# Scan over chunks: the tail behind the reciprocal as multiply-and-add by halves of the heads, v awaited half by half

## The diff under test

Behind the reciprocal, v is written as (x * s_r - r) * rate + ((x * s_a - a) + sum_a) * s_eta, where x is kh, a is x times the squared weights (sum_a is their mean over the 16 values), and the s values are one column for each half of the heads. Each operation works on one half with these columns as scalar operands. The factor 1/16 of that mean moves into a third copy of the weights, so the first operation of the step writes three products in place of two, and the factor 16 moves into the copy of eta. TensorE's blocks that add v to kh wait for the first half, run four blocks, wait for the second half, and run four more; v's semaphore counts two a chunk. All other users of v wait for both.

```diff
--- before.py
+++ after.py
@@ -1114,16 +1114,15 @@
     B = 2 * C
     V = carve(S["work"], ATT + [
         ("q_k", (2, 4 * B)), ("kq_bd", (2, 2 * B)), ("k_back", (2, 2 * B)), ("products", (2, 4 * B)),
-        ("state", (2 * DK,)), ("one_a", (2, 2 * DK)), ("terms", (2, 5 * (DK + 1))),
-        ("sums", (2, 6)), ("rho", (2,)), ("by_rho", (2, 6)), ("root", (2,)), ("rate", (2,)),
-        ("u", (2, DK)), ("w", (2, DK)), ("xx", (2, 2 * DK)), ("e", (2, DK)), ("f", (2, DK)), ("y", (2, DK)),
+        ("state", (2 * DK,)), ("one_a", (2, 3 * DK)), ("terms", (2, 6 * (DK + 1))),
+        ("sums", (2, 6)), ("rho", (2,)), ("by_rho", (2, 3)), ("root", (2,)), ("rate", (2,)),
+        ("from_a", (2, DK)), ("from_r", (2, DK)), ("scaled_a", (2, DK)),
         ("v", (2, 2 * DK)), ("zero", (2 * DK,)), ("gate", (NT, D))])
     S["gate"] = V["gate"]
     kt, qt, r, eta = (V[n] for n in ("kt", "qt", "r", "eta"))
     halves = lambda t: t.rearrange("p (f n) -> p f n", f=2)
-    terms = V["terms"].rearrange("p f (g e) -> p f g e", g=5)
-    one_a = V["one_a"].rearrange("p f (g e) -> p f g e", g=2)
-    xx = V["xx"].rearrange("p f (g e) -> p f g e", g=2)
+    terms = V["terms"].rearrange("p f (g e) -> p f g e", g=6)
+    one_a = V["one_a"].rearrange("p f (g e) -> p f g e", g=3)
     state, kq_bd, v = (V[n] for n in ("state", "kq_bd", "v"))
 
     q_k = V["q_k"].rearrange("p u (f n) -> p u f n", f=2)
@@ -1153,7 +1152,7 @@
             w = d["ln_w"]
             for f in range(2):
 
-                sp.dma_start(one_a[:, f, 1, :], w[f * HH:(f + 1) * HH, :].unsqueeze(1).broadcast_to([HH, C, DK])
+                sp.dma_start(one_a[:, f, 0, :], w[f * HH:(f + 1) * HH, :].unsqueeze(1).broadcast_to([HH, C, DK])
                              ).then_inc(a_in, 16)
 
             for part, loaded in ((slice(0, CT), r_first), (slice(CT, NC), r_rest)):
@@ -1226,7 +1225,7 @@
         @block.scalar
         def _(act):
             act.wait_ge(a_in, 32)
-            act.activation(one_a[:, :, 0, :], one_a[:, :, 1, :], ACT.Square).then_inc(setup, 1)
+            act.activation(one_a[:, :, 1, :], one_a[:, :, 0, :], ACT.Square).then_inc(setup, 1)
 
             def prepared(i, u):
 
@@ -1269,9 +1268,9 @@
         def _(pe):
             at = lambda n: pe.to_reg(n) if later(n) else n
 
-            def blocks(out, lhs, rhs, start, stop):
-
-                for f in range(2):
+            def blocks(out, lhs, rhs, start, stop, parts=(0, 1)):
+
+                for f in parts:
                     for b in range(0, P, B):
                         q = slice(b, b + B)
                         mm = pe.matmul(out[q, f], lhs[q, f], rhs[q, f],
@@ -1303,22 +1302,25 @@
 
             def finish(i, u):
 
-                done = at(i + 1)
+                done, both = at(i + 1), at(i * 2 + 2)
                 pe.wait_ge(zeroed, 1)
-                pe.wait_ge(v_ready, done)
+                pe.wait_ge(v_ready, both)
                 pe.wait_ge(kq_ready, done)
                 blocks(halves(ps_o[u][:, 0:2 * DK]), halves(kq_bd[:, u]), halves(v[:, u]),
                        False, True).then_inc(o_ps, 1)
 
             def body(i, u):
-                now, both = at(i), at(i * 2)
+                now, one, both = at(i), at(i * 2 - 1), at(i * 2)
                 pe.wait_ge(zeroed, 1)
-                pe.wait_ge(v_ready, now)
                 pe.wait_ge(products_ready, now)
                 last = halves(v[:, 1 - u])
-
-                blocks(halves(ps_kh[u][:, 0:2 * DK]), products[:, 1 - u, :, B:2 * B], last,
-                       False, True).then_inc(kh_ps, 1)
+                kh, turned = halves(ps_kh[u][:, 0:2 * DK]), products[:, 1 - u, :, B:2 * B]
+
+                pe.wait_ge(v_ready, one)
+                blocks(kh, turned, last, False, True, (0,))
+                pe.wait_ge(zeroed, 1)
+                pe.wait_ge(v_ready, both)
+                blocks(kh, turned, last, False, True, (1,)).then_inc(kh_ps, 1)
                 pe.wait_ge(zeroed, 1)
                 pe.wait_ge(k_back_ready, both)
                 blocks(halves(ps_s[:, 0:2 * DK]), k_back(1 - u), last, False, False).then_inc(s_ps, 1)
@@ -1355,14 +1357,13 @@
             dve.memset(V["zero"], 0.0).then_inc(zeroed, 1)
             dve.memset(V["terms"], 0.0).then_inc(step, 1)
             dve.wait_ge(step, 1)
-            dve.memset(terms[:, :, 3, DK:DK + 1], float(DK) * EPS).then_inc(step, 1)
+            dve.memset(terms[:, :, 4, DK:DK + 1], float(DK) * EPS).then_inc(step, 1)
             dve.wait_ge(setup, 1)
-            dve.tensor_scalar(one_a[:, :, 1, :], one_a[:, :, 0, :], float(DK), None, ALU.mult).then_inc(step, 1)
-            dve.wait_ge(step, 3)
+            dve.tensor_scalar(one_a[:, :, 2, :], one_a[:, :, 1, :], 1.0 / DK, None, ALU.mult).then_inc(step, 1)
             dve.memset(one_a[:, :, 0, :], 1.0).then_inc(step, 1)
             dve.wait_ge(step, 4)
             dve.wait_ge(r_first, 16 * HH)
-            base, OPS = 4, 14
+            base, OPS = 4, 13
 
             def turn_k(i, u):
 
@@ -1380,44 +1381,43 @@
                 eta_i = eta[:, bass.ds(i, 1), :].rearrange("p a f -> p (a f)")
                 r_i = chunk(r, i)
                 x_ps = halves(ps_kh[u][:, 0:2 * DK])
-                x = terms[:, :, 0, 0:DK]
-                sums, rho, by_rho, u_, w = V["sums"], V["rho"], V["by_rho"], V["u"], V["w"]
-                dve.tensor_copy(sums[:, :, 5], eta_i).then_inc(step, 1)
+                x, a = terms[:, :, 0, 0:DK], terms[:, :, 1, 0:DK]
+                sums, rho, by_rho = V["sums"], V["rho"], V["by_rho"]
+                from_a, from_r, scaled_a, rate = V["from_a"], V["from_r"], V["scaled_a"], V["rate"]
+                dve.tensor_scalar(sums[:, :, 5], eta_i, float(DK), None, ALU.mult).then_inc(step, 1)
                 dve.wait_ge(kh_ps, i + 1)
-                dve.tensor_tensor(terms[:, :, 0:2, 0:DK], x_ps.unsqueeze(2).broadcast_to([P, 2, 2, DK]),
+                dve.tensor_tensor(terms[:, :, 0:3, 0:DK], x_ps.unsqueeze(2).broadcast_to([P, 2, 3, DK]),
                                   one_a, ALU.mult).then_inc(step, 1)
-                dve.tensor_tensor(terms[:, :, 2, 0:DK], x_ps, r_i, ALU.mult).then_inc(step, 1)
+                dve.tensor_tensor(terms[:, :, 3, 0:DK], x_ps, r_i, ALU.mult).then_inc(step, 1)
                 upto(2)
-                dve.tensor_tensor(terms[:, :, 3:5, 0:DK], terms[:, :, 0:2, 0:DK],
+                dve.tensor_tensor(terms[:, :, 4:6, 0:DK], terms[:, :, 0:2, 0:DK],
                                   x.unsqueeze(2).broadcast_to([P, 2, 2, DK]), ALU.mult).then_inc(step, 1)
                 upto(4)
 
-                dve.tensor_reduce(sums[:, :, 0:4], terms[:, :, 1:5, :], AX_X, ALU.add).then_inc(step, 1)
+                dve.tensor_reduce(sums[:, :, 0:4], terms[:, :, 2:6, :], AX_X, ALU.add).then_inc(step, 1)
                 upto(5)
                 dve.reciprocal(rho, sums[:, :, 2]).then_inc(rho_ready, 1)
-                dve.scalar_tensor_tensor(out=u_, in0=f2(sums[:, :, 0]), scalar=1.0 / DK, in1=terms[:, :, 1, 0:DK],
-                                         op0=ALU.mult, op1=ALU.subtract).then_inc(step, 1)
                 dve.wait_ge(rho_ready, i + 1)
 
-                dve.tensor_tensor(by_rho[:, :, 0:5:2], sums[:, :, 1:6:2], rho.unsqueeze(2).broadcast_to([P, 2, 3]),
+                dve.tensor_tensor(by_rho, sums[:, :, 1:6:2], rho.unsqueeze(2).broadcast_to([P, 2, 3]),
                                   ALU.mult).then_inc(step, 1)
-                upto(7)
-                dve.tensor_tensor(by_rho[:, :, 1], by_rho[:, :, 2], by_rho[:, :, 4], ALU.mult).then_inc(step, 1)
-                dve.tensor_tensor(w, u_, f2(by_rho[:, :, 4]), ALU.mult).then_inc(step, 1)
-                upto(8)
-                dve.tensor_tensor(xx, x.unsqueeze(2).broadcast_to([P, 2, 2, DK]),
-                                  by_rho[:, :, 0:2].unsqueeze(3).broadcast_to([P, 2, 2, DK]),
-                                  ALU.mult).then_inc(step, 1)
+                upto(6)
+                for f in range(2):
+                    dve.scalar_tensor_tensor(out=from_a[:, f], in0=x[:, f], scalar=by_rho[:, f, 1:2], in1=a[:, f],
+                                             op0=ALU.mult, op1=ALU.subtract).then_inc(step, 1)
+                    dve.scalar_tensor_tensor(out=from_r[:, f], in0=x[:, f], scalar=by_rho[:, f, 0:1], in1=r_i[:, f],
+                                             op0=ALU.mult, op1=ALU.subtract).then_inc(step, 1)
                 dve.wait_ge(root_ready, i + 1)
-                dve.scalar_tensor_tensor(out=V["rate"], in0=V["root"], scalar=-1.0, in1=eta_i, op0=ALU.mult,
+                dve.scalar_tensor_tensor(out=rate, in0=V["root"], scalar=-1.0, in1=eta_i, op0=ALU.mult,
                                          op1=ALU.mult).then_inc(step, 1)
-                upto(10)
-                dve.tensor_tensor(V["e"], xx[:, :, 0], r_i, ALU.subtract).then_inc(step, 1)
-                dve.tensor_tensor(V["f"], xx[:, :, 1], w, ALU.add).then_inc(step, 1)
-                upto(12)
```

(11 more changed lines are left out.)

## What the kernel has to compute

```python
def step(S, inp):
    qi, ki, vi, ei = inp
    kh = jnp.einsum('bchd,bhde->bche', ki, S)
    target = vi - ki
    mu = jnp.mean(kh, -1, keepdims=True)
    rstd = jax.lax.rsqrt(jnp.var(kh, -1, keepdims=True) + EPS)
    kh_hat = (kh - mu) * rstd
    g = w * kh_hat + b - target
    gw = g * w
    v_new = (gw - jnp.mean(gw, -1, keepdims=True) - kh_hat * jnp.mean(gw * kh_hat, -1, keepdims=True)) * rstd
    A = jnp.einsum('bchd,bshd->bhcs', qi, ki)
    A = jnp.where(tri, A, 0.0) * jnp.transpose(ei, (0, 2, 1))[:, :, None, :]
    qh = jnp.einsum('bchd,bhde->bche', qi, S) - jnp.einsum('bhcs,bshe->bche', A, v_new)
    o = qi + _ln(qh, w, b)
    S = S - jnp.einsum('bchd,bche->bhde', ki * ei[..., None], v_new)
    return (S, o)
```

## Where the time went without the edit

| | before |
|---|---|
| median of 3 runs | 896.0 us |
| span of the profiled execution | 895.8 us |
| VectorE busy in the whole span | 466.2 us (52%) |
| TensorE busy in the whole span | 672.9 us (75%) |
| VectorE busy between 395 and 480 us, within the scan | 73.72 of 85 us |
| TensorE busy there, granted clock | 53.82 of 85 us, 0.50 |
| end of the write of v to the next read of kh | 0.57 us, or 0.78 us in the steps behind the loop's edge |
| VectorE tensor_scalar with two column scalars, 128x256 (line 871) | 0.41 us |
| VectorE copy, 128x256 (line 673) | 425 ns |

### One profiled run, no edit

How to read it: one execution, slowest core, us unless ns; L and a number is a source line. 1 busy time by engine, 2 the same in 40 slices (tenths; PEclk the granted TensorE clock), 3 DMA queues, 4 the chain that set the end, 5 groups by cost and what they waited for, 6 DMA issues and landing times. The chain is left out here.

```text
span 895.8 us, 26519 instructions
## 1 busy us (share of the span) xinstructions
PE 672.9 (75%) x8376; PEld 449.1 (50%) x8377; DVE 466.2 (52%) x2121; ACT 233.5 (26%) x972; POOL 379.0 (42%) x546
## 2 busy tenths in 40 slices
PE   6777999999980983256666666417998999999980
PEld 5454555555540542255555555315665555555540
DVE  4731333333336339288888888896652333333325
ACT  3212232323220441022222222223322323232320
POOL 1453666666640005122222222280165666666640
PEclk9986999999995995555555555557699999999995
DMA  9991222222207211710000000010102222223206
GB/s 306 347 319 54 79 76 75 74 78 66 42 13 241 73 59 40 79 34 21 23 23 23 23 24 23 19 30 12 36 1 63 77 74 71 75 75 71 42 12 234
DMA packets 55427, 69.61 MB, mean 78 GB/s; under 512 B 26294, under 2 KB 47510, under 8 KB 54304
## 3 DMA queue, kind: packets, MB, share of 16 engines
q1 hardware_dynamic: 39216, 37.55, 14.1%
q0 software_dynamic: 12096, 24.95, 10.0%
q10 hardware_dynamic: 4080, 6.69, 2.2%
HBM read 52.35 MB, written 24.90 MB: 86 GB/s over the span
## 5 line engine op out<-in xcount | busy, mean ns | idle before, releaser
L724 PE MATMUL bank<-w_gu,work 128*128 x504 | 199.9, 520 | 2.7 <-ACT work L685 2.5
L1277 PE MATMUL bank<-work 32*32 32x16 f32 x6112 | 126.6, 227 | 83.9 <-issue 42.2
L1277 PEld LDWEIGHTS bank<-work 32*32 32x32 f32 x6112 | 114.3, 152 | 96.3 <-issue 93.9
L616 POOL DMA_INDIRECT res_d<-work x126 | 127.3, 1010 | 74.4 <-issue 50.4
L612 POOL DMA_INDIRECT work<-xln_d,work x126 | 122.6, 973 | 81.3 <-issue 48.7
L724 PEld LDWEIGHTS bank<-w_gu,work 128*128 128x128 f32 x504 | 87.0, 192 | 78.6 <-issue 46.1
L662 DVE TENSOR_TENSOR work<-work,bank 128x192 f32<-128x192 f32 x126 | 44.7, 355 | 153.4 <-ACT work L694 153.4
L694 ACT ACTIVATE work<-bank 128x192 f32<-128x192 f32 x126 | 41.6, 330 | 262.3 <-PE bank L724 262.3
L673 DVE COPY work<-bank 128x256 f32<-128x256 f32 x126 | 53.5, 425 | 92.7 <-PE bank L742 92.7
L1185 POOL TENSOR_TENSOR work<-work,own_head 128x64 f32<-128x64 f32 x64 | 20.5, 321 | 161.1 <-DVE work L1373 148.0
L742 PE MATMUL bank<-w_d,work 64*128 x252 | 87.7, 428 | 0.0
(11 more groups left out here) (217 smaller groups left out, 1086.0 us busy)
## 6 DMA issues: line engine op xcount, KB each, us to landing
w_gu<-w_gu_in SPq DMA_DIRECT2D x3, 3456.0 KB, 26.9
work<-res_d SPq DMA_DIRECT2D x16, 512.0 KB, 7.4
w_d<-w_d_in SPq DMA_DIRECT2D x3, 1152.0 KB, 30.1
xln_d<-work SPq DMA_DIRECT2D x16, 128.0 KB, 2.5
work<-xln_d,work POOLq DMA_INDIRECT x126, 3.2
res_d<-work POOLq DMA_INDIRECT x126, 2.4
w_gu<-w_gu_in ACTq DMA_DIRECT2D x1, 1920.0 KB, 11.6
w_d<-w_d_in SPq DMA_DIRECT2D x3, 576.0 KB, 33.7
```

Source lines behind the costliest of these rows:

```text
L616: pool.indirect_dma_start(S["res_d"], bass.IndirectOffsetOnAxis(ap=put4[:, u:u + 1], axis=0), y[:, u, :], None, bounds_check=last_row, oob ...
L724: mm = pe.matmul(ps_gu[u % 2][:, 0:2 * I], xt[:, u % 2, f * P:(f + 1) * P], S["w_gu"][:, bass.ds(e, 1), f * 2 * I:(f + 1) * 2 * I], start= ...
L1277: mm = pe.matmul(out[q, f], lhs[q, f], rhs[q, f], start=start and f == 0, stop=stop and f == 1, skip_group_check=True, tile_position=(b, b))
```

## A guess before measuring

VectorE's dependent chain was taken to bound the scan. v 0.29 and 0.20 us earlier, less a longer first operation and TensorE's wait, left about 0.20 us a step, taken as 0.17: 64 x 0.17 = 11 us, so 885 us, between 877 and 894.

## Measured

Change in run time: +1.8%.

The changed kernel takes 916.1 us (median of 4 runs, 915.3 to 918.0), the kernel before 895.6 us in the same comparison. The ratio is 1.0184, with a 95% interval of 1.015 to 1.0217: it is slower by 1.5 to 2.2%. The forecast was 885 us, faster.

A forecast was written before the change was run, and what follows sets the result against it.

The forecast's parts named there:

- What bounds the scan: Scan: VectorE's dependent operations set the pace of 3.20 us a chunk; TensorE only answers between v and its product's next read.
- The sum without the columns: Tail behind the reciprocal: v's halves 0.29 and 0.20 us earlier, about 0.20 us a step left, 0.17 on average, 11 us.
- the price of a 16-element operation: New half-size VectorE operations: each occupies 0.08 us before its successor starts and lasts 0.17, with some 0.01 more each.
- The counter-evidence: VectorE's 256-element operation with two column scalars, 0.41 us, is no longer than a plain one, which speaks against the danger.
- The danger: Eight new small operations: column scalars hold up successors 0.06 us each, 0.48 us a step, about 909 us; slower over 1%: 0.12.
- TensorE following the first half: TensorE's product behind v: its first half exceeds the 0.09 us between v's halves, so it follows the first nearly in full.
- TensorE's extra wait: TensorE's added wait between the halves of v: an estimated cost of 0.03 to 0.05 us a step.
- The larger first operation: First operation of the step: 32 more elements cost 0.03 us, on the path.

## Looking back

### Why the prediction was wrong

**The main cause.** The change is slower because each column used as a scalar operand costs VectorE about 0.06 us, and it put ten of them on the loop-carried chain. Half-size operations took 172 ns with constants, 231 ns with one column and 292 ns with two; with one, their successor started 0.15 us behind them instead of 0.09. With constants in place of all ten columns and nothing else of the scan changed, the kernel went from 1.018 to 0.982 of the time before, about 33 us, of which 29 us lay in the scan, and the end of v moved from 1.84 to 1.29 us behind the reciprocal's start.

**What bounds the scan: right in the main.** The prediction took VectorE's dependent chain, with TensorE's answer between two steps, as the pace of the scan. A step grew by 0.286 us on average and the scan by 18.0 us of the 20.3 us between the spans; no operation of the tail was held up by another engine. The remaining 2.3 us lie outside the scan and are of the size in which runs of one kernel differ. One link was missing. Between v and the next reciprocal a 128x64 multiplication of VectorE ends with work of GpSimd, not with TensorE's product (rows in the last section). GpSimd's work starts from transposes behind the write of v, so it moves with v. With v written in halves the transposes began 0.08 us ahead of v's end instead of 0.02, and GpSimd's work moved with them. This accounts for the difference between v, which came 0.34 us later, and the step, which grew by 0.06 less.

**The sum without the columns: right in size.** The prediction had the half-size operations start at 0.40 us behind the reciprocal's start and v end at 1.30 us, against 1.50 before, and put the gain at 0.17 us a step, 11 us in all. With constants v ended at 1.29, and the scan took 190.4 us against 201.6: 0.18 us a step, 11 us. The kernel was 1.8% faster than the one before (1 us or less of it from a long operation outside the scan, where eight uses lost 0.12 us each), so restructuring the tail has value. Two terms behind that sum were other than forecast, the first half's head start and the longer first operation, both below.

**The step that failed: the price of a 16-element operation.** The prediction let each new half-size operation last 0.17 us and start its successor after 0.08 to 0.09. That was read from line 1040 of the kernel before, which multiplies by a constant. The new operations read their scalars from a column; they took 0.23 us and let the successor start 0.15 us later, and those with two columns 0.29 and 0.20. From the reciprocal to v's end the tail was forecast at 1.30 us and took 1.84. The terms: four multiply-and-subtract operations at 0.06 more each (0.24), two operations with two columns at 0.12 more each (0.24), and the two that write v, 0.06 more between their starts and 0.06 more in the last one's length (0.12); 0.05 of that had been spent waiting for a result anyway, which leaves the measured 0.55.

**The counter-evidence was misread.** The prediction named this very danger, 0.06 us for each operation, and put the kernel at about 909 us if it held. It set it aside because a 256-element operation with two columns (line 871, 0.41 us) was no longer than a 256-element copy (line 673, 425 ns). But that copy reads PSUM (bank in its row) and the other reads SBUF (work), as the costs by shape of the kernel before show:

```profile
L673 DVE COPY work<-bank 128x256 f32<-128x256 f32 x126 | 53.5, 425 | 92.7 <-PE bank L742 92.7
...
L871 DVE TENSOR_SCALAR work<-work 128x256 f32<-128x256 f32 x8 | 3.2, 405 | 0.3 <-ACT work L891 0.3
```

With constants, line 871's operation took 286 ns: the two columns had cost 0.12 us there too, hidden by the wrong standard. The Trainium skill, page "VectorE: DVE Perf Modes", section "The perf-mode tier table (the rule you actually need)" with its part "Why PSUM operands drop a tier", has tensor_copy and tensor_scalar in fp32 at two elements a cycle from SBUF and one from PSUM. The two times agree in direction: 286 ns from SBUF with constants, 425 ns from PSUM. The right pair stood in the trace of the kernel before, both 128x256, with two tensors in SBUF as inputs, line 804 with one column and line 1047 with none:

```profile
L804 DVE SCALAR_TENSOR_TENSOR work<-work,mix x64: 476/480/485, 274.5 to 893.1; 128x256 f32<-128x256 f32 x64
```

The starts, from the timeline:

```profile
884.24 9.32 DVE L804 SCALAR_TENSOR_TENSOR work<-work,mix 128x256 f32<-128x256 f32 x23 [0.87 <-DMA work<-res_d]
```

```profile
354.56 0.42 DVE L1047 TENSOR_TENSOR work<-work 128x256 f32<-128x256 f32 x1
354.90 0.42 DVE L1036 TENSOR_REDUCE work<-work 128x16 f32<-128x256 f32 x1
```

One column: 0.48 us long, starts (9.32 - 0.48) / 22 = 0.40 us apart. No column: 0.42 us long, the successor 0.34 us later. Both differences are 0.06 us. The two are different operations, but at 16 elements and without a column both took about 173 ns.

**The danger was also undercounted.** It was priced by operation, eight times 0.06 = 0.48 us. With one column taken out of each of two operations the kernel went from 1.018 to 1.008 of before, 9 us, so the price is by column, and there are ten. The sum for it was wrong too: 0.48 us on top of a v that ends at 1.30 is 1.78, 0.28 us later than before and not 0.2, and 0.48 less the forecast gain of 0.17 is 0.31 us a step, or 916 us and not 909. That this meets the measured 916.1 us is luck: v ended at 1.84, and 0.06 us came back behind it.

**TensorE following the first half: wrong, and small.** The prediction let the product follow the first half of v nearly in full, and took off an estimated 0.03 to 0.05 us for TensorE's extra wait; no run shows that term. After the change the halves end 0.15 us apart, TensorE's first block starts about when the second half ends, and kh is read 0.51 us behind v's end instead of 0.57. With the wait for both halves restored, it was read 0.61 us behind, the scan grew by 2.1 us, 0.03 us a step, and the kernel's time didn't move measurably (1.020 against 1.018). With only the write of v halved in the kernel before, the time was the same (1.000, 0.997 to 1.003): v ended 0.07 us later, and the multiplication two places behind the read ended 0.07 us sooner behind v, with GpSimd's work. As far as that work sets its end, an earlier product is worth nothing.

**The larger first operation: no net cost.** Its 32 more elements were forecast to cost 0.03 us a step. From its start to the sums' start it takes 0.68 us in steps behind the loop's edge and 0.61 in the others, before and after. The first operation is 0.03 us longer and the one after next, which ends with GpSimd's work, 0.03 us shorter. The prediction had not foreseen that.

### What to carry to other kernels

On a chain of tiny dependent operations, price each operand form by a row with the same form: a column scalar cost 0.06 us an instruction here, more than a third of a 16-element operation, and twice that with two columns. A broadcast operand of a full-width tensor_tensor, with independent operations filling the latency, beat half-size multiply-and-add on such a chain: 1.50 against 1.84 us for the same result. Before a longer operation is used to show that something is free, check that what it is measured against reads from the same memory. And before an input is brought forward, look whether the operation behind it ends by that input or by another engine's work.

### What the runs showed of the hardware

- A column scalar cost the same time at both lengths measured: 0.12 us for two columns at 16 elements (172 to 292 ns) and at 256 (286 to 405 ns). The Trainium skill, page "DVE: scalar operands, raw-bit mode, write accounting and state across instructions", section "1. Scalar operands", says that a pointer scalar does not take up the second tensor stream. The rows agree so far that nothing is added per element.
- The 128x64 multiplication behind the read of kh has the same shape in all kernels, but its duration lies between 224 and 401 ns, with medians of 316 ns before, 284 after, 352 with constants and 226 with TensorE waiting for both halves. GpSimd runs multiplications at the same time, and in most steps the two ends go together. One step each before the change, after it, and with TensorE waiting for both halves:

```profile
472.01 0.32 POOL L1189 TENSOR_TENSOR work<-work,own_head 128x64 f32<-128x64 f32 x1
...
472.10 0.32 DVE L1391 TENSOR_TENSOR work<-work 128x64 f32<-128x64 f32 x1
```

```profile
474.45 0.32 POOL L1188 TENSOR_TENSOR work<-work,own_head 128x64 f32<-128x64 f32 x1
...
474.57 0.28 DVE L1393 TENSOR_TENSOR work<-work 128x64 f32<-128x64 f32 x1
```

```profile
453.62 0.32 POOL L1188 TENSOR_TENSOR work<-work,own_head 128x64 f32<-128x64 f32 x1
...
453.84 0.23 DVE L1390 TENSOR_TENSOR work<-work 128x64 f32<-128x64 f32 x1
```

In the first two VectorE's operation starts 0.09 and 0.12 us behind GpSimd's and ends 0.41 and 0.40 us behind GpSimd's start. Its end lies 0.39 to 0.41 us behind the start of one of GpSimd's multiplications in 59 of 62 steps before and in 58 of 62 after. In the third it starts 0.22 us behind GpSimd's, too late for that, and runs its shortest time, 0.23 us. So the later the product came, the shorter the operation was, which gave back part of a delay. No run moved GpSimd's work, so that it holds VectorE's operation up is read from the traces and not tested.
